# Sums of a state-space scan by accumulating DMAs, two slots each, in place of GpSimd additions

## What was changed

GpSimd's product takes two slots in one instruction (two tiles of `du` against the same row of B), and each addition of a ring buffer into `y` becomes part of an accumulating DMA of two slots (128 x 1024 float32, 512 KB) from the ring to `y`, issued from GpSimd's queue. Each of the four pairs of ring buffers has a semaphore of its own, raised by 16 when its DMA has landed. Products run two pairs ahead. In a step the sum of the pair before now stands ahead of the next product. GpSimd's loop over the sequences is written out; the other engines keep theirs. The diff, cut to its core:

```diff
-AHEAD = 3
+WIDE = 2
+WIDES = SLOTS // WIDE
+RING_WIDES = RING // WIDE
+AHEAD = 2
...
-SCAN_TAIL = 53
+SCAN_TAIL = {"pool": 27, "act": 53, "pe": 53, "dve": 53}
...
+        def summed(eng, b, g):
+
+            after(eng, f"ysum{g % RING_WIDES}", b, 16 * (g // RING_WIDES + 1))
...
+            if name == "pool":
+                for b in range(1, B):
+                    for s, k in ORDER[name]:
+                        if s not in ONCE:
+                            stages[s](b - 1 if is_late(name, s, k) else b, LOOP, k)
...
-            def dbu(b, i):
-                n, e = divmod(i, T)
+            def dbu(b, g):
+                n, e = divmod(g * WIDE, T)
+                at = g % RING_WIDES * WIDE
                 if n == 0:
-                    after(pool, "du_g", b, e + 1)
+                    after(pool, "du_g", b, e + WIDE)
                 after(pool, "evB", b, n + 1)
-                after(pool, "ysum", b, i - RING + 1)
-                if i == RING - 2:
+                summed(pool, b, g - RING_WIDES)
+                if g == RING_WIDES - 1:
                     after(pool, "smooth1_p", b, 2)
-                nc.gpsimd.tensor_tensor(ring[:, i % RING, :], du[:, e, :], Bs[:, n % 2, :], ALU.mult).then_inc(sems["dbu"], 1)
+                nc.gpsimd.tensor_tensor(ring[:, at:at + WIDE, :], du[:, e:e + WIDE, :],
+                                        Bs[:, n % 2, :].unsqueeze(1).broadcast_to([P, WIDE, L]), ALU.mult).then_inc(sems["dbu"], 1)
...
-            def add_up(b, i):
-
-                n, e = divmod(i, T)
-                after(pool, "cmul", b, i + 1)
-                if i == 0:
+            def add_up(b, g):
+
+                e = g * WIDE % T
+                at = g % RING_WIDES * WIDE
+                after(pool, "cmul", b, (g + 1) * WIDE)
+                if g == 0:
                     after(pool, "y_init", b, T)
-                if n:
-                    after(pool, "ysum", b, i - T + 1)
-                nc.gpsimd.tensor_tensor(y[:, e, :], y[:, e, :], ring[:, i % RING, :], ALU.add).then_inc(sems["ysum"], 1)
-
-            def scan(b, when, i):
-                if i + AHEAD < SLOTS:
-                    dbu(b, i + AHEAD)
-                if i:
-                    add_up(b, i - 1)
+                if g * WIDE >= T:
+                    summed(pool, b, g - T // WIDE)
+                pool.dma_start(y[:, e:e + WIDE, :], ring[:, at:at + WIDE, :], accum_op=ALU.add).then_inc(sems[f"ysum{g % RING_WIDES}"], 16)
+
+            def scan(b, when, g):
+                if g:
+                    add_up(b, g - 1)
+                if g + AHEAD < WIDES:
+                    dbu(b, g + AHEAD)
...
             def y_gate(b, when, h):
                 lo, hi = h * T // 2, (h + 1) * T // 2
                 after(dve, "gate_z_a", b, hi)
-                after(dve, "ysum", b, SLOTS)
+                for r in range(RING_WIDES):
+                    summed(dve, b, WIDES - 1 - r)
```

More of the change, by code:

```diff
@@ L69 @@
     "sp": pieces(("load", 0, 3), ("load_w", 0, 2), ("load_w2", 0, 1), ("store", 0, 1)),
-    "pool": pieces(("scan", 53, 9), ("ln_q", 0, 1), ("gate_z", 0, 1), ("scan", 62, 2), ("scan_end", 0, 1), ("soft", 0, 1),
-        ("gate_z", 1, 1), ("smooth1", 0, 1), ("weights", 0, 1), ("scan_go", 0, 1), ("ln_x", 0, 1), ("scan", 0, 6), ("smooth2", 0, 1),
-        ("scan", 6, 11), ("ln_f", 0, 1), ("scan", 17, 36)),
+    "pool": pieces(("scan", 27, 4), ("ln_q", 0, 1), ("gate_z", 0, 1), ("scan", 31, 1), ("scan_end", 0, 1), ("soft", 0, 1),
+        ("gate_z", 1, 1), ("smooth1", 0, 1), ("weights", 0, 1), ("scan_go", 0, 1), ("ln_x", 0, 1), ("scan", 0, 3), ("smooth2", 0, 1),
+        ("scan", 3, 5), ("ln_f", 0, 1), ("scan", 8, 19)),
     "act": pieces(("gelu1", 0, 4), ("scan", 53, 2), ("gelu1", 4, 2), ("scan", 55, 2), ("gelu1", 6, 1), ("scan", 57, 3), ("gelu1", 7, 1),
@@ L106, with is_late @@
 ONCE = {"weights", "load_w"}
-def is_late(stage, k):
-    return stage in LATE or (stage == "scan" and k >= SCAN_TAIL)
+def is_late(name, stage, k):
+    return stage in LATE or (stage == "scan" and k >= SCAN_TAIL[name])
 TAKES = {"ctx_t": [CK], "in_proj": [1] * T, "x_proj": [1], "y_add": [T], "dt_proj": [T], "cmax1": [1, 1], "xt_x": [T], "smooth1": [2], "hid": [1] * DK,
@@ L154 @@
        "x_proj_p": 1, "x_proj_a": 1, "x_proj_v": 6, "dt_proj_p": T, "dt_proj_a": 2 * T + 3, "soft_v": 1, "soft_g": 2 * T,
-       "evB": NS, "castB": NS, "castC": NS, "exp": SLOTS, "scan": SLOTS, "cmul": SLOTS, "dbu": SLOTS, "ysum": SLOTS,
+       "evB": NS, "castB": NS, "castC": NS, "exp": SLOTS, "scan": SLOTS, "cmul": SLOTS, "dbu": WIDES,  **{f"ysum{r}": 16 * WIDES // RING_WIDES for r in range(RING_WIDES)},
        "y_gate_v": 2, "y_add_p": T, "y_add_v": T, "y_init": T,
@@ L316, in walk @@
             for s, k in ORDER[name]:
-                if not is_late(s, k):
+                if not is_late(name, s, k):
                     stages[s](0, FIRST, k)
[L319 to L323, removed]
+            if name == "pool":
[3 more added lines that the diff above has]
+                            stages[s](b - 1 if is_late(name, s, k) else b, LOOP, k)
+            else:
+                with eng.Fori(1, B) as b:
+                    for s, k in ORDER[name]:
+                        if s not in ONCE:
+                            stages[s](b - 1 if is_late(name, s, k) else b, LOOP, k)
             for s, k in ORDER[name]:
-                if is_late(s, k):
+                if is_late(name, s, k):
                     stages[s](B - 1, LAST, k)
@@ L442, in scan_go @@
                     dbu(b, i)
-            def add_up(b, i):
-                n, e = divmod(i, T)
-                after(pool, "cmul", b, i + 1)
-                if i == 0:
-                    after(pool, "y_init", b, T)
-                if n:
-                    after(pool, "ysum", b, i - T + 1)
-                nc.gpsimd.tensor_tensor(y[:, e, :], y[:, e, :], ring[:, i % RING, :], ALU.add).then_inc(sems["ysum"], 1)
-            def scan(b, when, i):
-                if i + AHEAD < SLOTS:
-                    dbu(b, i + AHEAD)
-                if i:
-                    add_up(b, i - 1)
+            def add_up(b, g):
[3 more added lines that the diff above has]
+                if g == 0:
+                    after(pool, "y_init", b, T)
+                if g * WIDE >= T:
[6 more added lines that the diff above has]
+                    dbu(b, g + AHEAD)
             def scan_end(b, when, piece):
-                add_up(b, SLOTS - 1)
+                add_up(b, WIDES - 1)
             def weights(b, when, piece):
@@ L535, in dt_proj @@
             def dt_proj(b, when, piece):
-                after(act, "ysum", b, 0)
+                for r in range(RING_WIDES):
+                    summed(act, b, -1 - r)
                 for e in range(T):
@@ L566, in evac_b @@
                     after(act, "cmax1_p", b, n + 1)
-                after(act, "dbu", b, (n - 1) * T)
+                after(act, "dbu", b, (n - 1) * T // WIDE)
                 nc.scalar.activation(Bs[:, n % 2, :], bcB[:], ACT.Copy).then_inc(sems["evB"], 1)
@@ L1140, in scan @@
                 after(dve, "exp", b, i + 1)
-                after(dve, "dbu", b, i + 1)
+                after(dve, "dbu", b, i // WIDE + 1)
                 r = ring[:, i % RING, :]
```

## The program it belongs to

```python
delta = softplus(einsum('er,brl->bel', dt_proj_w, dt_lo) + dt_proj_b)
def step(state, xs):
    d_t, B_t, C_t, u_t = xs
    state = state * exp(d_t[..., None] * A) + (d_t * u_t)[..., None] * B_t[:, None, :]
    return state, einsum('ben,bn->be', state, C_t)
y = moveaxis(scan(step, state0, xs), 0, -1)      # 512 channels, 16 states, 512 steps
y = (y + D[None, :, None] * u) * silu(z)
```

## The kernel as it stood

| | |
|---|---|
| time, median of 3 runs | 1261.03 us (1260.99 to 1262.66) |
| span of the profiled execution | 1263.9 us |
| TensorE matmuls (PE) busy | 906.3 us, 72% |
| VectorE (DVE) busy | 937.1 us, 74% |
| ScalarE (ACT) busy | 644.4 us, 51% |
| GpSimd (POOL) busy | 779.0 us, 62% |
| DMA traffic | 40.80 MB, mean 32 GB/s |

### Profiler output for the unedited kernel

The page is one execution under the profiler, slowest core; times in us unless marked ns, Lnnn a source line. Parts: engine busy times, 40 slices in busy tenths (PEclk is TensorE's granted clock), DMA queues, the critical chain, the costliest instruction groups (busy, mean ns, idle before and its releaser), DMA issues.

```text
span 1263.9 us, 13340 instructions
## 1 busy us (share of the span) xinstructions
PE 906.3 (72%) x3956; PEld 502.4 (40%) x3956; DVE 937.1 (74%) x1148; ACT 644.4 (51%) x922; POOL 779.0 (62%) x625
## 2 busy tenths in 40 slices
PE   4423247797948488987858588988857588889588
PEld 2212126363325235554334235554234335555243
DVE  4789998869387988678387998678487998687311
ACT  2566346645726345836726345837626345847120
POOL 0158789976162779987171779987171779997000
PEclk9656558898788578988887678989887678999779
DMA  7303000000000002210100001310000000300000
GB/s 214 133 1 133 0 17 1 4 30 1 34 0 1 1 1 92 92 37 1 34 0 1 1 1 62 122 37 1 7 27 1 1 1 35 133 1 1 1 0 34
DMA packets 25806, 40.80 MB, mean 32 GB/s; under 512 B 7076, under 2 KB 9672, under 8 KB 25208
## 3 DMA queue, kind: packets, MB, share of 16 engines
q1 hardware_dynamic: 25720, 39.80, 9.0%
HBM read 35.60 MB, written 4.19 MB: 31 GB/s over the span
## 4 chain that ended last, share of the span: by engine, by line
PE 30%; DVE 21%; issue 19%; POOL 14%; ACT 12%; SPq 2%; DMA 1%; POOLq 0%; DVEq 0%; ACTq 0%
PE main L922 8%; PE main L740 8%; DVE ring L1143 6%; POOL ring L427 5%; POOL y L452 4%; PE main L975 3%; PE main L688 3%; DVE ring L1137 2%; PE main L756 2%; ACT fq L672 2%; POOL ring L434 1%; PE main L763 1%; PE main L770 1%; ACT L672 1%; ACT L573 1%
## 5 line engine op out<-in xcount | busy, mean ns | idle before, releaser
L452 POOL TENSOR_TENSOR y<-y,ring 128x512 f32<-128x512 f32 x256 | 340.9, 1333 | 165.2 <-ACT y L561 87.9
L1143 DVE TENSOR_TENSOR_SCAN ring<-dA,ring 128x512 f32<-128x512 f32 x256 | 310.9, 1216 | 60.5 <-ACT dA L573 55.9
L427 POOL TENSOR_TENSOR ring<-du,Bs 128x512 f32<-128x512 f32 x256 | 344.5, 1348 | 1.0 <-ACT Bs L568 1.0
L573 ACT ACTIVATE dA<-delta,A_c 128x512 f32<-128x512 f32 x256 | 174.1, 689 | 199.8 <-DVE ring L1143 198.9
L922 PE MATMUL main<-late,fq 128*128 128x512 f32 x512 | 234.1, 616 | 0.7 <-ACT fq L672 0.7
L1137 DVE TENSOR_TENSOR ring<-ring,bcC 128x512 f32<-128x512 f32 x256 | 169.1, 662 | 41.6 <-PE bcC L790 41.6
L740 PE MATMUL main<-hb,w_hl 128*128 128x256 f16 x1536 | 182.8, 280 | 18.4 <-ACT fq L672 9.3
L740 PEld LDWEIGHTS main<-hb,w_hl 128*128 128x128 f16 x1536 | 152.9, 101 | 51.0 <-ACT fq L672 12.4
L922 PEld LDWEIGHTS main<-late,fq 128*128 128x128 f32 x512 | 100.4, 198 | 126.8 <-issue 124.7
L434 POOL TENSOR_TENSOR ring<-ring,du 128x512 f32<-128x512 f32 x16 | 23.3, 1456 | 121.0 <-ACT ring L552 121.0
L790 PE MATMUL bcC<-bc,pick 96*128 96x512 bf16 x64 | 28.4, 444 | 63.4 <-DVE ring L1137 63.4
(11 more groups left out here) (230 smaller groups left out, 1330.3 us busy)
## 6 DMA issues: line engine op xcount, KB each, us to landing
late<-in_L_ffn_w_dram SPq DMA_DIRECT2D x5, 4096.0 KB, 15.1
xc<-in_x_dram SPq DMA_DIRECT2D x4, 1024.0 KB, 5.1
fq<-in_fside_BxS2xS_dram SPq DMA_DIRECT2D x4, 1024.0 KB, 5.3
out_dram<-x SPq DMA_DIRECT2D x4, 1024.0 KB, 11.7
c_sb<-in_ctx_dram SPq DMA_DIRECT2D x4, 512.0 KB, 9.9
late<-in_L_ffn_V_dram SPq DMA_DIRECT2D x1, 1024.0 KB, 13.5
late<-in_L_ffn_U_dram SPq DMA_DIRECT2D x8, 128.0 KB, 4.9
y<-in_L_ffn_W_dram SPq DMA_DIRECT2D x1, 1024.0 KB, 6.5
```

What stands on the lines that cost most here:

```text
L427: nc.gpsimd.tensor_tensor(ring[:, i % RING, :], du[:, e, :], Bs[:, n % 2, :], ALU.mult).then_inc(sems["dbu"], 1)
L452: nc.gpsimd.tensor_tensor(y[:, e, :], y[:, e, :], ring[:, i % RING, :], ALU.add).then_inc(sems["ysum"], 1)
L573: nc.scalar.activation(dA[:, i % 2, :], delta[:, e, :], ACT.Exp, scale=A_c[:, e, n:n + 1]).then_inc(sems["exp"], 1)
L1143: nc.vector.tensor_tensor_scan(r, dA[:, i % 2, :], r, 0.0, ALU.mult, ALU.add).then_inc(sems["scan"], 1)
```

## Forecast, written ahead of the run

GpSimd was taken to pace undisturbed scan slots, about 114 us of the 1263.9 us chain. Saving 34 us, less 5 us for first pairs and a few for TensorE and late stages, left about 26 us: 1235 us, range 1200 to 1295.

## On the chip

Change in run time: +1.5%.

| | before | after |
|---|---|---|
| time, median of 4 runs | 1261.26 us | 1280.28 us (1276.51 to 1289.86) |
| ratio after / before | | 1.0151, 95% interval 1.0107 to 1.0194 |
| profiled execution: time, span | span 1263.9 us | 1277.09 us, span 1275.3 us |
| GpSimd (POOL) busy, its issues included | 779.0 us | 538.5 us |
| VectorE (DVE) busy | 937.1 us | 943.1 us |

The kernel became 1.5% slower, 19 us, although GpSimd lost 240 us of busy time. First the page of the kernel after: its span, the chain that ended last by engine and by line, and the rows that answer to the earlier trace rows; then its DMA issues, for the earlier trace rows.

A forecast was written before the change was run, and what follows sets the result against it.

The forecast's parts named there:

- GpSimd's pace: Scan stage: GpSimd's 2.68 us per slot sets the pace; VectorE's 1.88 instead saves 30% of 114 us, 34 us.
- Issue and landing: GpSimd's queue and ring: an issue under about 1 us lets VectorE set the pace; landings to about 8 us hidden.
- The first pair: Start of each batch: the first pair comes one product, 1.3 us, later, giving 5 us back.
- The other side: Ring refilled late: accumulating DMAs land in over 10 us, 114 us become about 127, total about 1280 us; slower 0.36.

## Review

### Why the prediction was wrong

The range of 1200 to 1295 us held the measured 1280.28 us, but the direction was missed: faster was forecast, at 1235 us.

**GpSimd's pace: the step that failed.** The prediction reasoned that GpSimd, with 2.68 us per slot against VectorE's 1.88, set the pace of the scan stage, and that 30% of the 114 us in which its product and addition stood on the chain, 34 us, would go. It did not set the pace. VectorE's scan stood idle 60.5 us in all before, and 55.9 of them were ended by ScalarE's decay: at most 4.6 us could have been GpSimd's. In the three later sequences every product was ready 0.8 us or more ahead of the scan that reads it, 5.9 us in the median; only seven slots of the first sequence had 0.1 us. The ring of eight buffers let GpSimd be busy for long stretches without VectorE waiting for it. The prediction put a pair of slots at 5.4 us before and at 4.4 after; in the later sequences it took 4.8 us in the median before and 5.5 after. A share of the chain says who was busy there, not what a shorter instruction would save. With 240 us of GpSimd's busy time gone, the scan was idle 62.2 us, no less than before.

**What was missing: GpSimd's instructions hold up VectorE's.** The sum had no term for it, and it is the main cause of the loss. The change makes GpSimd's instructions longer (a product of 2.60 us in place of 1.35) and puts an issue of 0.88 us straight ahead of a product. A clip (the instruction of VectorE that holds the values ahead of a quantised product within bounds) that arrives meanwhile stands still through both: that of one operand grew from 0.68 to 3.52 us in three of the four sequences, and TensorE waits for it. With double products and GpSimd's own additions, and no accumulating DMA at all, the kernel took 1280.15 us, and the whole loss of its later sequences (18.3 us) was longer instructions of VectorE (18.7); with accumulating DMAs and single products it took 1270.96. With the four clips per sequence left out of both kernels the change cost 0.7 us by the medians (1253.81 to 1254.50) in place of 19, and 4.1 us by the spans of the profiled executions in place of 11.4. By the trace, the three later sequences lose 24.3 us; 11.5 of them are the longer clips themselves, and without the clips 12.6 are still lost. So about half of that loss goes through the clips. Another 4.6 us are longer waits of the scan at the two places where VectorE's loop over the sequences comes round; with half sums or GpSimd's own additions most of that growth is absent. What releases the scan there is not shown, and the rest of the loss stays open.

**Issue and landing: right away from the weight load.** An issue under 1 us was assumed; it took 0.90 us in the mean. Landings up to 8 us were said to be hidden; the median was 4.6. Beside the 4 MB weight load they rose to 11.0 us and the load itself from 15.1 to 25.1 us; there a product waited up to 5.4 us, and once in each of the three later sequences the scan started 2.3 to 3.1 us later, but ScalarE's decay would have held it two slots on anyway, and the delay was gone there. The Trainium skill, "DMA: Bandwidth & Descriptors", section "Anatomy of one DMA — SWDGE (gpsimd) path", fits a DMA issued from GpSimd by 2.0 us plus bytes / 436e3 us, which gives an estimate of 3.2 us for 512 KB. The measured 4.6 us decides.

**The first pair: not seen.** The sum gave back 5 us because the first pair of every sequence would come one product later. Of the start of the first sequence's scan, 1.7 us later, two clips that grew by 1.08 us each account for all.

**The other side.** The way named for a slower kernel, landings over 10 us at about 1280 us, has the measured time and not its cause; that the numbers agree is luck. With half of every sum left out, landings of 3.8 us and half the wait for them, the kernel took 1296.98 us: the issue grew from 0.90 to 1.29 us, and VectorE was busy for 30.6 us more than before the change.

**Where the gain went.** The first sequence did gain 11.9 us by its last scan. Some of it is what the prediction had in mind: there, and only there, the scan waited for GpSimd's product, 2.8 us in five places, and these waits are gone. Another part is the hold-up the other way round: a 128x4 instruction of VectorE took 5.37 us before, behind five of GpSimd's instructions in a row, and 1.96 after. The later sequences lost 5.3, 10.7 and 8.3 us. What else made the first sequence faster was not tried.

### What to carry to other kernels

Before work is taken off an engine, look in the rows of its consumer for who ended the idle time: an engine that is busy and hardly ever waited for gives little back. When GpSimd's instructions are merged or get DMA issues beside them, list VectorE's copy-like instructions and those with two SBUF operands that run at the same time, and price each at its own time plus the GpSimd work that can stand ahead of it without a wait. Keep such GpSimd work short, and away from the VectorE instructions that TensorE waits for.

### What was not expected of the hardware

A waiting VectorE instruction is not always next. Here is the kernel before, a 128x4 instruction of VectorE in the first sequence, with the instructions of GpSimd that ran meanwhile (timeline: start us, us, engine, line, operation, out<-in):

```profile
230.54 5.37 DVE L1274 TENSOR_SCALAR sig<-th 128x4 f32<-128x4 f32 x1
...
230.95 1.27 POOL L452 TENSOR_TENSOR y<-y,ring 128x512 f32<-128x512 f32 x1
...
232.17 1.27 POOL L427 TENSOR_TENSOR ring<-du,Bs 128x512 f32<-128x512 f32 x1
...
233.39 1.27 POOL L452 TENSOR_TENSOR y<-y,ring 128x512 f32<-128x512 f32 x1
...
234.61 1.27 POOL L427 TENSOR_TENSOR ring<-du,Bs 128x512 f32<-128x512 f32 x1
...
235.82 1.21 DVE L1143 TENSOR_TENSOR_SCAN ring<-dA,ring 128x512 f32<-128x512 f32 x1
```

It arrives while GpSimd's instruction before these runs, and four more go ahead of it; it ends at 235.91, 0.03 us after the last. In the third sequence a clip got in between a product and an addition of GpSimd and took 1.49 us. What decides between the two was not found.

The issue of an accumulating DMA cost GpSimd 0.90 us for 512 KB in one piece per partition and 1.29 us for 256 KB in two: in these two sizes the pieces count, not the bytes. And the sums disturb other transfers: beside them the 4 MB load took 25.1 us in place of 15.1, and 18.4 beside the half sums.
